# Waiting for each group of gathered rows before the next group is issued

**Profiler page.** How to read it: one execution, slowest core, us unless ns; L and a number is a source line. 1 busy time by engine, 2 the same in 40 slices (tenths; PEclk the granted TensorE clock), 3 DMA queues, 4 the chain that set the end, 5 groups by cost and what they waited for, 6 DMA issues and landing times.

```text
span 211.5 us, 2762 instructions
## 1 busy us (share of the span) xinstructions
PE 114.9 (54%) x1052; PEld 103.0 (49%) x1052; DVE 75.0 (35%) x181; ACT 72.6 (34%) x179; POOL 79.8 (38%) x89
## 2 busy tenths in 40 slices
PE   1696701000007967120759963200799997798695
PEld 0584601000007756111659852210599896797595
DVE  3794015000006760000646900050230977970800
ACT  6883700000006400063296410050254327443821
POOL 3777777777700077775000077776000000000000
PEclk9999975555555995555587995555589999799999
DMA  6558932562100011211000011121000000000000
GB/s 186 132 161 242 274 106 76 187 230 61 51 12 5 2 37 53 62 50 50 0 0 6 5 37 50 50 57 54 3 2 6 3 0 3 0 3 3 3 0 0
DMA packets 6291, 11.96 MB, mean 57 GB/s; under 512 B 2683, under 2 KB 3295, under 8 KB 6150
## 3 DMA queue, kind: packets, MB, share of 16 engines
q1 hardware_dynamic: 3509, 6.15, 9.5%
q0 software_dynamic: 2624, 5.38, 9.0%
q10 hardware_dynamic: 144, 0.26, 0.4%
HBM read 10.65 MB, written 0.00 MB: 50 GB/s over the span
## 4 chain that ended last, share of the span: by engine, by line
PE 43%; issue 23%; another core or an unknown queue 20%; ACT 7%; DVE 4%; DMA 3%; SPq 0%; DVEq 0%; ACTq 0%
PE ps L698 12%; PE ps L736 8%; PE ps L677 5%; PE ps L660 5%; PE ps L663 4%; PE ps L748 3%; PE ps L643 3%; ACT z L490 3%; DVE z L582 2%; DMA ids_i<-in_ids_dram 2%; DMA tab<-in_tbl_dram 1%; ACT emb_t L481 1%; PE ps L630 1%; ACT tab_hi L430 1%
## 5 line engine op out<-in xcount | busy, mean ns | idle before, releaser
L415 POOL DMA_INDIRECT rows<-in_tbl_dram,ids_i x82 | 79.0, 964 | 66.5 <-PE ps L677 39.4
L660 PE MATMUL ps<-hot,tab_hi 125*128 125x256 f32 x88 | 31.3, 373 | 35.9 <-ACT emb_t L460 31.8
L548 DVE TENSOR_SCALAR hot<-ps,row_no 125x256 fp32r<-125x256 f32 x73 | 29.8, 476 | 58.4 <-remote 54.4
L698 PE MATMUL ps<-emb_t 128*64 128x52 f32 x512 | 26.4, 242 | 38.4 <-issue 35.9
L490 ACT COPY z<-ps 32x80 f32<-32x80 f32 (+2 forms) x80 | 25.8, 322 | 52.3 <-remote 33.1
L698 PEld LDWEIGHTS ps<-emb_t 128*64 128x64 f32 x512 | 22.9, 155 | 41.7 <-issue 39.5
L660 PEld LDWEIGHTS ps<-hot,tab_hi 125*128 125x128 f32 x88 | 23.6, 268 | 37.1 <-ACT emb_t L460 32.2
L663 PE MATMUL ps<-hot,tab_lo 125*128 125x256 f32 x88 | 29.9, 356 | 1.3 <-DVE tab_lo L536 0.9
L582 DVE COPY z<-ps 32x80 f32<-32x80 f32 (+2 forms) x42 | 13.2, 314 | 33.5 <-PE ps L698 16.8
L460 ACT COPY emb_t<-ps 128x256 f32<-128x256 f32 x11 | 6.6, 600 | 53.4 <-remote 45.3
L663 PEld LDWEIGHTS ps<-hot,tab_lo 125*128 125x128 f32 x88 | 23.4, 266 | 2.8 <-issue 1.6
(11 more groups left out here) (48 smaller groups left out, 93.0 us busy)
## 6 DMA issues: line engine op xcount, KB each, us to landing
tab<-in_tbl_dram SPq DMA_DIRECT2D x6, 448.0 KB
rows<-in_tbl_dram,ids_i POOLq DMA_INDIRECT x82
w_fold<-w_pair SPq DMA_DIRECT2D x1, 1024.0 KB
w<-in_W_top_dram SPq DMA_DIRECT2D x1, 512.0 KB
tab<-in_tbl_dram SPq DMA_DIRECT2D x6, 52.0 KB
x_rows<-in_r_dense_features_dram ACTq DMA_DIRECT2D x1, 256.0 KB, 3.1
w_x<-in_W_top_dram SPq DMA_DIRECT2D x1, 256.0 KB
h_t<-in_W_top_dram SPq DMA_DIRECT2D x1, 256.0 KB
```

Source lines behind the costliest of these rows:

```text
L415: pool.indirect_dma_start(out=rows[:, t % 2, gathered.index(f), :], out_offset=None, in_=tables[f - 1], in_offset=bass.IndirectOffsetOnAxi ...
L548: nc.vector.tensor_scalar(hot[0:RP, k % OHB], ps[0:RP, IDV[h] + n % 2, 0:HB], row_no[0:RP, c:c + 1], None, ALU.is_equal).then_inc(hot_dve, 1)
L660: nc.tensor.matmul(bank, tab_hi[0:RP, n, c], one_hot, start=c == 0, stop=False)
L698: last = nc.tensor.matmul(ps[32 * q:32 * (q + GT), bank, col:col + GC], emb_t[:, t, b0:b0 + GT, :].rearrange("p b f -> p (b f)"), emb_t[:, ...
```

**Old kernel.**

- time, median of 3 runs: 216.26 us (212.95 to 217.72)
- the profiled execution: 213.26 us, its span 211.5 us
- granted TensorE clock, mean: 0.758
- PE busy: 114.9 us (54%)
- ScalarE, VectorE busy: 72.6 us, 75.0 us
- GpSimd busy: 79.8 us (38%)
- chain that ended last: PE 43%, issue 23%, another core or an unknown queue 20%
- queue of the gathers: 2624 packets, 5.38 MB, 9.0% of the 16 DMA engines
- two instruction queues: 8 packets, 0.13 MB; 6 packets, 0.04 MB
- idle before the gathers' line: 66.5 us, of it 39.4 waiting for the transposes

**Computes.**

```python
e = jnp.stack([tbl_0[ids[:, 0]], tbl_1[ids[:, 1]], ..., tbl_25[ids[:, 25]]], axis=1)   # (512, 26, 128)
combined = jnp.concatenate([dense[:, None, :], e], axis=1)
interactions = jnp.einsum('bfd,bgd->bfg', combined, combined)
iu, ju = jnp.triu_indices(27, k=1)
z = jnp.concatenate([dense, interactions[:, iu, ju]], axis=1)
h = jnp.concatenate([z, dense], axis=1)                  # (512, 607)
h = jnp.maximum(h @ W_top1 + b_top1, 0.0)                # 512 wide
h = jnp.maximum(h @ W_top2 + b_top2, 0.0)                # 256 wide
y = h @ W_top3
```

**Modification.** Before the first gather of every group but the very first, GpSimd waits until all rows of the group before it have landed. The gathers themselves, their order and their buffers stay.

```diff
                     pool.wait_ge(group_ps, (t - 1) * NG)
                 for g, group in enumerate(groups_of(t)):
+                    if g:
+                        pool.wait_ge(rows_in[t][g - 1], 16 * sum(f > 0 for f in features(groups_of(t)[g - 1])))
+                    elif t:
+                        pool.wait_ge(rows_in[t - 1][NG - 1], 16 * len(features(groups_of(t - 1)[NG - 1])))
                     for f in features(group):
                         if f:
                             pool.indirect_dma_start(
```

**Outcome.** New time over old: 0.8214, so faster.

The changed kernel takes 174.94 us (median of 10 runs, 173.62 to 176.43); beside it the kernel before took 213.06 us (10 runs). The ratio is 0.8214, with a 95% interval of 0.8182 to 0.8246: 38 us are gone. Some executions of a kernel fall in a slower state, and ratios compare the others alone, so that they can differ a little from the quotient of the medians beside them.

A forecast was written before the change was run, and what follows sets the result against it. GpSimd was taken as the bound: start 4.4, 82 gathers 102.7, landing waits 38 and 26 put the last rows at about 171 us; plus 19.6 is about 191, less a few. Predicted 190 us, range 174 to 216.

The forecast's parts named there:

- The stalls go: ScalarE, VectorE and TensorE's Gram products: about 70 us of standing behind the unbroken gather stream, most of it to go.
- The queue drains, and a late delivery can pass: At GpSimd's wait after each group: the gather queue empties, letting late deliveries through, so most of 70 us goes.
- Instructions arriving late: On ACT, DVE and PE: stalls read as instructions delayed behind the stream of gathers, about 70 us in all.
- GpSimd becomes the bound: Order of work: bound by GpSimd after the change, last rows landing at about 171 us, 22 later than before.
- the work behind the last group: Chain after the last transposes of tile 3: 19.6 us, added to the last rows' landing at 171 us.
- The landing waits: One GpSimd wait per group: 11 of 3.5 us make 38, 13 of 2 us make 26.
- The rival: Late deliveries do not pass in short pauses; 61 us of work follow the last gather: about 232 us; slower given 0.20.

The follow-up runs named there:

- 1.44 us: Kernel before, no landing wait; a 128-column scratch fill after each gather, which the next gather waits for, spaces gathers evenly: 190.15 us, ratio 0.8858.

**Why the prediction was right, and what in it was not.**

**The main cause.** The kernel is faster by 38 us, 174.94 against 213.06, because its gathers come farther apart. Back to back, one every 1.25 us, they delay the other engines; at some 1.7 us, where the waits for landings put them, they do not. With no wait for landing, but a filler on GpSimd that puts a gather every 1.73 us, the kernel took 175.09 us, ratio 0.8213, the same as the change's 0.8214. ScalarE and VectorE had 149.8 us of waits for an unknown releaser before, 7.4 with the change and none with the filler. Whether it is the distance itself or the mean number of gathers under way, which falls with it, no run tells.

**The stalls go: right.** I read the standstills of ScalarE and VectorE (37.6 and 29.3 us) and TensorE's 35.9 us at issue in the Gram products as the work of dense gathers, and expected most of them to go. The 35.9 became 3.1. Two runs back this: with the waits in tiles 0 and 1 only, TensorE again lost 43.0 us at issue from 83 us on and the time was 203.53 us; with the 40 gathers of tiles 2 and 3 replaced by plain loads of the same size from SyncE (of other rows, so without the lookup), it lost 1.1 us there and the time was 165.36 us.

**"The queue drains, and a late delivery can pass": wrong.** This was my reason why a wait helps. A wait moved behind the first gather of the next group, so that the queue never empties, gave 209.75 us, which seemed to bear it out. But that run's gathers came every 1.33 us. At 1.73 us with the queue never empty all of the gain is there, and with the queue emptied only every 10 us or so, at 1.49 us per gather, the time was 182.79 us. By distance between gathers, as ratios to the kernel before: 1.33 us, 0.979; 1.44 us, 0.886; 1.49 us, 0.858; 1.71 us, the change, 0.821; 1.73 us, the filler, 0.821. The landing waits act as a brake on GpSimd, and nothing more was shown of them. My forecast had no term for the distance; that the waits happened to stretch it far enough is luck, as far as my reason goes.

**"Instructions arriving late": not shown.** The records speak for late signals from TensorE instead. Before the change VectorE started at 63.90 us on a matmul recorded at 25.65, ScalarE at 63.87 on one recorded as early, while ScalarE's own signal let TensorE start 0.05 us after its copy ended. The trace also speaks against instructions: between 42 and 66 us of the kernel before no packet moved on either instruction queue, and between 60 and 66 us none on any queue, so that the two engines did not restart at 63.9 us on a block that had just landed. I had no run that separates a late signal from a late end of the matmul itself, and none that says what carries it. The Trainium skill, Runtime: NRT & Kernel Launch, section Instruction fetch mechanics, has each engine fetch its instructions in blocks of 16 KiB over a DMA queue of its own, mostly hidden. The trace agrees on the blocks (8 packets, 0.13 MB in one instruction queue; the other's 6 packets are smaller, 0.04 MB); no run here shows such a fetch as late.

**GpSimd becomes the bound: right.** The chain that ended last now goes through gathers and landings (DMA 39% and GpSimd 32% of the span, where TensorE had 43% before), and the work behind the last group takes 20.7 us against the 19.6 forecast. It would be shorter but for the clock: TensorE waited for the last rows at a granted clock of about 0.5, its lower level of 1.2 GHz, and tile 3's 128 Gram matmuls took 5.73 us where an undisturbed tile at the higher clock took 3.87 before.

**The landing waits: over-sized.** This is the term that put my 190 us too high; the measured time is only 1 us above the lower end of my range, 174. I charged 38 us for 11 early waits at 3.5 and 26 us for 13 later ones at 2, 64 us on top of the gathers' own pace; the change adds 23 waits, not 24, and 8 of them, not 11, fall in the first 60 us. Measured, the gathers start from 4.21 to 149.35 us, 145.14 us; 81 steps of 1.25 are 101.25, so the 23 waits added some 43.9 us, 1.9 each. Only three early ones were long (idle 3.8, 5.4 and 3.5 us). From 43 us on the idle time at a landing wait is 1.7 to 1.8 us, at the last one 2.2, and 2.3 at the two where the transposes came last; 0.3 of each replaces a gap that was there anyway. So the last rows landed at 151.8 us, not 171, and 151.8 + 20.7 is 172.5, the span. The Trainium skill, DMA: Bandwidth & Descriptors, section Anatomy of one DMA, gives a fixed cost of about 2.0 us plus bytes over 436 GB/s, which is an estimate of 2.15 us for 64 KB. The trace has 2.4 to 2.5 from the start of the gather to the landing, a little more than that, and the measured figure decides. GpSimd's own 0.95 us and the usual gap of 0.3 in it were already in my pace, so 2 us on top of the pace count part of it twice.

**The rival** (late deliveries do not pass in so short a pause, stalls as long as the gathers, 232 us) did not come: the gathers now take 145 us, but at the distance that the waits give them the stalls are gone.

**What to carry to other kernels.**

When several engines stand for a releaser that the profile cannot name, or for signals that were long due, look at what another engine issues during just those stretches, and whether the standstill ends a few us after it stops. A dense stream of GpSimd gathers was such a source here, though it took only 9% of the DMA engines' time (18% in the later bursts): space it out, and find the pace by trial, since a slower stream may give a faster kernel. A change that adds a wait also changes a rate; a filler with no wait tells the two apart.

**What the runs showed of the hardware that was not expected.**

- Gathers of 128 rows of 512 bytes every 1.25 us held up what ScalarE and VectorE wait for from TensorE by up to 38 us. Where 40 gathers ran on without a break VectorE stood 59.8 us: the unit of 64 Gram products that it and ScalarE were to copy was recorded by 100.6 us, and both started at 138.31.
- TensorE's matmuls then came one at a time, 2.1 to 2.8 us apart (138.51, 140.61, 142.72, 145.51, 148.31 in the kernel before), and 0.7 us apart once the last gather had been issued (148.31, 149.02, 149.73). At 1.73 us both effects were gone; at 1.44 us they were partly there (134.7 us of waits for an unknown releaser, 19.2 us of TensorE's idle time at issue in the Gram products). The way from one to the other was not traced in finer steps.
- The queues moved only some 50 GB/s in the two later bursts. Plain loads from SyncE at one 64 KB load every 0.52 us had no such effect.
- SyncE's issues suffer too: its 20 weight loads took 16.06 us to issue in the kernel before and 8.35 in the changed one.
- What it is in a GpSimd gather that does this (the writing of its descriptors, the reading of them, or the way the rows are fetched) stays open.
